# Layer 0 experts: one factor spread kept per set of eight woven experts, the SiLU multiplied by it on GpSimd, five weight groups in flight, and shorter VectorE preparation

## The chip, the cores and the metric

The program runs on the 8 cores of one Trainium2 chip. Every core runs the same instructions on its own 256 tokens (128 partitions by two tiles). The time is that of the device in microseconds, for the slowest core. The kernel before took 657.5 us in the median of three runs (654.81 to 657.89).

Engines are named as in the profile: PE is TensorE's matmul and PEld its weight load, DVE is VectorE, ACT is ScalarE, POOL is GpSimd, SP is SyncE, which issues the DMAs. A trailing q (PEq, SPq) is an engine's sequencer.

## The reference, cut to what matters

The model has four layers, each with an attention and a feed-forward part. The change is in the feed-forward part of layer 0, a mixture of 32 experts of hidden width 176 with the six best experts of each token, and shared experts of width 352:

```python
combine = combine.at[jnp.arange(T)[:, None], topk_i].add(topk_w)   # [T, 32], six non-zero a row

def body(acc, ew):
    wg_e, wu_e, wd_e, w_e = ew
    h = jax.nn.silu(x @ wg_e) * (x @ wu_e)
    return (acc + h @ wd_e * w_e[:, None], None)
routed, _ = jax.lax.scan(body, jnp.zeros_like(x), (wg, wu, wd, combine.T))
shared = jax.nn.silu(x @ swg) * (x @ swu) @ swd
return (routed + shared).reshape(b, s, d)
```

The other work that the change touches prepares weights of later layers: an int8-like rounding of layer 2's keys and values (`clip(round(x / s), -127, 127) * s` with `s` the largest magnitude over 127), and the block format of layer 3's weights (32 values share an exponent, `clip(q, -6, 6)`).

## The kernel before, in words

**The stage.** `l0_ffn` has two parts. The first (`l0f_route`) normalizes the tokens, finds the six best experts and leaves `weightT`, the 32 factors of every token in three bfloat16 parts (96 rows by 256 tokens). The second (`l0f`) computes all experts densely. Their hidden rows are laid one after the other, 32 x 176 = 5632 routed and 352 shared ones, and cut into NB = 47 blocks of 128 rows (the last has 96); RB = 44 blocks are routed. Two blocks make a group, and the weights of a group (512 KB of gate and up columns in `l0f_up`, 256 KB of down rows in `l0f_down`) are loaded together into a ring of RING = 4 places.

**A block** goes like this. PE computes the gate product into PSUM `ps_g` and the up product into `ps_u` (`ups`, L1122: each is two float32 products, which the trace counts as four matmuls of 256 columns). For a routed block it also multiplies `expert_of` by `weightT` (L1126, one bfloat16 matmul of 256 columns): a matrix of ones and zeros that says which expert each of the block's 128 rows belongs to, so the result is that expert's factor for every token, spread over the rows. ACT applies SiLU to `ps_g` (L1153, into `half`). DVE multiplies `half` by the up product (L1165) and by the spread factor (L1168, into `hid`); in the three shared blocks the second one is a multiplication by a gate scalar (L1170). PE then multiplies `hid` by the down rows and accumulates in `ps_y` (`downs`, L1134, four matmuls). The program of PE is `ups(b)`, a piece of preparation, `downs(b - LAG)` with LAG = 2. The gate matmuls of block b wait until DVE has made `hid` of block b - 2 (DEPTH = 2 PSUM buffers).

**Work ahead.** The class `Ahead` lays pieces of the preparation of layers 1, 2 and 3 between the blocks, in an order written out in tables of block numbers: on PE the key projections (L697) and sums (L710); on ACT sums of magnitudes (L822), ternary rounding (L804, L808, L811) and value rounding (L775, L781); on DVE the largest value (L859), a clip of the values (L867), rounding of the keys in four pieces (`round_keys`, L884 to L905, eight times) and the block format in six pieces (`round_mx`, L538 to L942, six times). The rounded results are turned by DMA transposes into `KT`, `V`, `l3f_up` and `l3f_down`. Every engine does these pieces in its own program order, after its own part of block b.

**SP** takes one step for each later group: wait until `downs` of the blocks in the ring place are done, issue the transposes that are due (`turns`, which wait for DVE or ACT to have made the rounded values), issue the two loads of the next group, and then loads for later layers (`sync`, some with waits of their own). At the end of the stage SP waits for the last transposes.

**Staging.** Each part is a `Block`: all engines begin it together. Before a part GpSimd clears the semaphores of the part before it (L70). GpSimd has no other work in the second part of the stage. `expert_of` is built by ACT at the start of the program (L428).

Of the kernel before, what the change touches and what calls it, by code (L numbers as in the profile page):

```python
# [598 lines left out]
class Ahead:  # L599
# [4 lines left out]
    def __init__(self, nc, a, env, sb):  # L604
# [5 lines left out]
        self.work, self.shared = sb("work", [P, MX_WIDE]), sb("shared", [P, 3, MX_WIDE // MX_BLOCK])  # L610
        self.v_top, self.v_inv = sb("v_top", [P, 2]), sb("v_inv", [P, KD])
        self.keys, self.k_scale, self.k_inv = sb("keys", [P, NT, D]), sb("k_scale", [P, NT, L2_HEADS]), sb("k_inv", [P, NT, L2_HEADS])
# [135 lines left out]
    def scalar(self, act, b):  # L748
# [5 lines left out]
        for o, first in enumerate(ROUND_VALUES_AT):  # L754
            if b - first in (3, 4):
                self.shift_values(act, o, b - first - 3)
            elif b - first in (6, 7):
                self.whole_values(act, o, b - first - 6)
# [18 lines left out]
    def whole_values(self, act, o, half):  # L777
        act.wait_ge(self.sem["v_clipped"], o + 1)
# [90 lines left out]
    K_LINKS = (3, 3, 3, 2)  # L869

    def round_keys(self, dve, u, part):
# [6 lines left out]
        heads = self.keys[:].rearrange("p n (h d) -> p (n h) d", d=L2_HEAD)  # L878
# [1927 lines left out]
```

## Time and profile before

| | |
|---|---|
| median of three runs | 657.5 us (654.81 to 657.89) |
| profiled execution, time | 650.66 us |
| its span (slowest core, core 1) | 649.0 us |
| spans of all cores | 639.8 to 649.0 us |
| PE busy | 514.6 us (79% of the span) |
| DVE busy | 464.3 us (72%) |
| ACT busy | 359.9 us (55%) |
| POOL busy | 55.0 us (8%) |
| HBM read | 51.57 MB |
| the expert part (`l0f`) | 182.6 to 349.5 us of the span |

Busy time counts an engine's instructions without the register, branch, semaphore and DMA-issuing ones. Matmuls overlap, so the sum of their durations exceeds PE's busy time. In a row of groups, the numbers after the bar are the busy time in us, the mean duration of one in ns, and then the idle time of that engine just before them with what ended it. PEclk is the TensorE clock that was granted, as a share of 2.4 GHz.

### The profile page before, as it was taken

To read this page: it belongs to the slowest core of one execution; us is meant where nothing else is said; L and a number is where in the kernel's file an instruction comes from. 1 tells how busy PE (TensorE), PEld (TensorE's weight loads), DVE (VectorE), ACT (ScalarE), POOL (GpSimd) and SP (SyncE) were. 2 spreads that over 40 slices of the span, in tenths; PEclk is the share of its full clock that TensorE was granted. 3 is DMA by queue.
4 is the path that set the end of the run, shared out by engine and by line. 5 is a ranking of instruction groups with operands and counts; after the bars stand their busy time and mean duration, and the time that the engine had idled before them with its cause. 6 is when DMAs were issued, how large, how long until landed. Compare 5 with 4: busy or idle time off the path is not lost. (4 is left out here: it accounts for less than half of the span.)

```text
span 649.0 us, 9414 instructions; the slowest of 8 cores (639.8 to 649.0 us)
## 1 busy us (share of the span) xinstructions
PE 514.6 (79%) x2996; PEld 358.9 (55%) x2996; DVE 464.3 (72%) x1182; ACT 359.9 (55%) x843; POOL 55.0 (8%) x96
## 2 busy tenths in 40 slices
PE   0899999997899888899987849958788755697733
PEld 0688888885478766788766538512222222364512
DVE  4577777775469999899894735488888854765365
ACT  6577777774375158426533524588888861542321
POOL 1122222220100000000001341000000000000000
PEclk9999999997999999899999869965555555698975
DMA  8502222360646947986962055049899893000000
GB/s 233 206 2 98 98 98 98 108 201 0 148 139 177 231 128 197 253 187 145 274 147 50 1 181 123 26 90 163 164 164 152 159 151 73 0 2 2 0 1 16
DMA packets 130657, 76.04 MB, mean 117 GB/s; under 512 B 100560, under 2 KB 126256, under 8 KB 129456
## 3 DMA queue, kind: packets, MB, share of 16 engines
q1 hardware_dynamic: 130608, 75.44, 48.0%
q8 instruction: 24, 0.39, 0.2%
q14 instruction: 25, 0.20, 0.1%
HBM read 51.57 MB, written 0.26 MB: 80 GB/s over the span
## 5 line engine op out<-in xcount | busy, mean ns | idle before, releaser
L2119 ACT ACTIVATE l2x_r<-l2x_ps_s,l2x_shift,l2x_q_scale 128x512 int16<-128x512 f32 (+1 forms) x96 | 87.2, 915 | 15.8 <-DVE l2x_shift L2150 14.5
L2134 DVE TENSOR_REDUCE l2x_top<-l2x_ps_s 128x1 f32<-128x512 f32 (+1 forms) x96 | 79.7, 863 | 14.2 <-PE l2x_ps_s L2086 13.9
L2086 PE MATMUL l2x_ps_s<-KT,l2x_QT 64*128 64x512 bf16 x128 | 66.8, 599 | 24.0 <-ACT l2x_r L2119 21.8
L1122 PE MATMUL l0f_ps_g<-HT,l0f_up 128*128 128x256 f32 (+1 forms) x188 | 49.7, 387 | 16.0 <-DVE l0f_hid L1168 10.3
L319 PE MATMUL l0x_ps<-l0x_w_buf,l0x_xs 128*128 128x256 f32 (+1 forms) x256 | 51.7, 347 | 8.3 <-ACT l0x_xs L448 6.5
L1153 ACT ACTIVATE l0f_half<-l0f_ps_g 128x256 f32<-128x256 f32 (+1 forms) x47 | 17.8, 380 | 65.1 <-PE l0f_ps_g L1122 65.1
L319 PEld LDWEIGHTS l0x_ps<-l0x_w_buf,l0x_xs 128*128 128x128 f32 x256 | 41.9, 202 | 14.5 <-issue 5.7
L1122 PE MATMUL l0f_ps_u<-HT,l0f_up 128*128 128x256 f32 (+1 forms) x188 | 48.8, 383 | 0.0
L1122 PEld LDWEIGHTS l0f_ps_g<-HT,l0f_up 128*128 128x128 f32 (+1 forms) x188 | 34.0, 189 | 26.2 <-issue 8.7
L1134 PE MATMUL l0f_ps_y<-l0f_down,l0f_hid 128*128 128x256 f32 (+1 forms) x188 | 48.1, 379 | 0.0
L386 ACT ACTIVATE l0x_normal<-l0x_ps,l0x_shift,l0x_rstd 128x128 f32<-128x128 f32 x96 | 37.0, 456 | 10.4 <-DVE l0x_shift L471 10.4
L2086 PEld LDWEIGHTS l2x_ps_s<-KT,l2x_QT 64*128 64x128 bf16 x128 | 10.3, 104 | 57.6 <-ACT l2x_r L2119 54.1
L1122 PEld LDWEIGHTS l0f_ps_u<-HT,l0f_up 128*128 128x128 f32 (+1 forms) x188 | 35.8, 191 | 5.0
L1134 PEld LDWEIGHTS l0f_ps_y<-l0f_down,l0f_hid 128*128 128x128 f32 (+1 forms) x188 | 33.0, 190 | 7.0
L299 POOL TENSOR_TENSOR l0x_rstd<-l0x_var,minus_half 128x3 f32<-128x3 f32 x32 | 27.2, 850 | 108.7 <-DVE l0x_var L464 108.7
L458 DVE BATCH_NORM_STATS2 l0x_stats<-l0x_ps 128x6 f32<-128x128 f32 x96 | 22.1, 286 | 19.4 <-PE l0x_ps L319 15.0
L365 PE MATMUL l0x_ps<-l0x_p_buf,l0x_cat 128*128 128x256 f32 x128 | 33.7, 408 | 1.5 <-DVE l0x_cat L142 1.5
L2099 PEld LDWEIGHTS l2x_ps_o<-V,l2x_rT 128*128 128x128 f16 x512 | 16.2, 105 | 28.7 <-issue 28.7
L365 PEld LDWEIGHTS l0x_ps<-l0x_p_buf,l0x_cat 128*128 128x128 f32 x128 | 24.1, 198 | 6.7 <-DVE l0x_cat L142 1.9
L1165 DVE TENSOR_TENSOR l0f_half<-l0f_half,l0f_ps_u 128x256 f32<-128x256 f32 (+1 forms) x47 | 19.7, 420 | 10.4 <-PE l0f_ps_u L1126 4.5
L2099 PE MATMUL l2x_ps_o<-V,l2x_rT 128*128 128x16 f16 x512 | 19.0, 175 | 5.9 <-DMA l2x_rT<-l2x_r 5.9
L399 ACT ACTIVATE l0x_qT<-l0x_ps,small 128x256 f32<-128x256 f32 x32 | 18.0, 564 | 9.6 <-PE l0x_ps L332 9.6
(465 smaller groups left out, 1065.7 us busy)
## 6 DMA issues: line engine op xcount, KB each, us to landing
l0f_up<-in_l0f_up SPq DMA_DIRECT2D x23, 512.0 KB, 5.4
l0x_w_buf<-in_l_w SPq DMA_DIRECT2D x8, 1024.0 KB, 6.7
l0f_down<-in_l0f_down SPq DMA_DIRECT2D x23, 256.0 KB, 5.7
l0x_p_buf<-in_l_p SPq DMA_DIRECT2D x8, 512.0 KB, 8.2
l3x_wo<-in_l3x_o SPq DMA_DIRECT2D x1, 2048.0 KB, 14.3
CT<-in_ctxT SPq DMA_DIRECT2D x1, 1792.0 KB, 23.1
l1f_up<-in_l1f_upT SPq DMA_DIRECT2D x1, 1024.0 KB, 10.4
l1f_up<-in_l1f_gateT SPq DMA_DIRECT2D x1, 1024.0 KB, 13.5
```

What stands on the lines that cost most here:

```text
L299: nc.gpsimd.tensor_tensor(rstd[:, of(att)], var[:, of(att)], env.minus_half[:, of(att)], ALU.pow).then_inc(g("rstd_made"), 1)
L319: ins = mm(ps_ab[:, att, j:j + cnt, :], xs[:, LIN.index(lin), k, tile(m)], w[:, k, s0:s0 + cnt, :], start=(k == 0), stop=(k == KD - 1))
L365: ins = mm(ps_y[:, n, :], cat[:, m % DEPTH, c, :], p_buf[:, grp % RING, c, :], start=(m == 0 and c == 0), stop=(m == UNITS - 1 and c == 2 ...
L386: ins = nc.scalar.activation(normal[:, m % DEPTH, j, :], ps_ab[:, att, c, :], ACT.Identity, scale=rstd[:, j:j + 1], bias=shift[:, j:j + 1])
L458: nc.vector.bn_stats(stats[:, att * NORMS + c, :], ps_ab[:, att, c, :]).then_inc(g("counted"), 1)
L1122: ins = nc.tensor.matmul(ps, up[:, i % RING, 2 * k + w, j * P:j * P + r], HT[:, k, :], start=(k == 0), stop=(k == KD - 1))
L1134: ins = nc.tensor.matmul(ps_y[:, n, :], hid[0:r, s, n * P:(n + 1) * P], down[0:r, i % RING, j, :], start=(b == 0 and n == 0), stop=(b == N ...
L1165: nc.vector.tensor_tensor(half[0:r, s, :], half[0:r, s, :], ps_u[0:r, s, 0, :], ALU.mult).then_inc(half_made, 1)
L2086: ins = nc.tensor.matmul(bank_of(bank, width)[:, c:c + L2_BANK], QT[rows, h // PAIR, n * P:(n + 1) * P], KT[rows, h // PAIR, first + c:fir ...
L2099: ins = nc.tensor.matmul(ps_o[:, n, of_group * HD:(of_group + 1) * HD], rT[:, m % TURNS_OUT, t, :].bitcast(F16), V[:, t, h * HD:(h + 1) * ...
L2119: nc.scalar.activation(r[:, m % TURNS_OUT, first:first + width], bank_of(bank, width), ACT.Exp, scale=q_scale[:, n, h:h + 1], bias=shift[: ...
L2134: nc.vector.tensor_reduce(top[:, m % DEPTH, k:k + 1], bank_of(bank, width), AX.X, ALU.max).then_inc(topped, 1)
```

## The change

- **Woven columns.** The host lays the routed hidden rows in another order. Eight experts make a set, and a block of 128 rows holds 16 rows of each of them. All 11 blocks of a set (OF_SET = 44 / 4) then have the same map from row to expert, so `expert_of` shrinks from 5632 to 512 columns, and PE computes the spread factor once per set (4 times) instead of once per block (44 times). DVE copies it from PSUM to `share` in SBUF.
- **GpSimd** gets a program in the second part: for each routed block it multiplies `half` (after SiLU) by `share` in place, 44 times. DVE is left with one multiplication per block, `half` by the up product into `hid`; the shared blocks take one SCALAR_TENSOR_TENSOR in place of two instructions.
- **Deeper buffers.** RING 4 to 5 (the fifth group is loaded in the routing part), `half` and `ps_u` 2 to 3, `hid` 3 to 4, LAG 2 to 3. The gate matmuls of block b wait for SiLU of block b - 2, the up matmuls for `hid` of block b - 3.
- **SP** issues a group's loads ahead of the transposes of its step, and takes the transposes up to two blocks earlier (TURNS_EARLY = 2). Some load and value steps in the tables move by 1 to 4 blocks (MX_LOAD_AT 12 to 16, L2F_LOADS_AT 8 to 10, L1X_LOADS_AT 34 to 36).
- **Less preparation on DVE.** Keys: the product with the inverse scale is written as int16, which takes the place of the two rounding and clipping instructions, and the third bfloat16 part is written by the subtraction itself. Values: the clip is gone. Block format: the second rounding step writes `mx` in bfloat16, and the two limits are applied there, with bfloat16 limits. This also moves the wait for the earlier transposes of `mx` from the sixth piece to the fourth.

```diff
-SUMS_AT, TOTALS_AT = (0, 2, 5, 16, 26, 36), (6, 28, 38)
+SUMS_AT, TOTALS_AT = (0, 2, 5, 16, 26, 37), (6, 28, 39)
-L2F_LOADS_AT, MX_LOAD_AT, MX_SECOND_AT, L1X_LOADS_AT = (8, 20, 32), 12, 2, 34
+L2F_LOADS_AT, MX_LOAD_AT, MX_SECOND_AT, L1X_LOADS_AT = (10, 20, 32), 16, 2, 36
...
-            dve.wait_ge(g["v_shifted"], 2 * (o + 1))
-            v = self.stage[:, o, :]
-            ts(v, v, ROUND + 127.0, ROUND - 127.0, ALU.min, ALU.max).then_inc(g["v_clipped"], 1)
...
-            link(tt(heads, heads, wide(self.k_inv), ALU.mult))
-            link(ts(self.keys[:], self.keys[:], ROUND, -ROUND, ALU.add, ALU.add))
-            link(ts(self.keys[:], self.keys[:], 127.0, -127.0, ALU.min, ALU.max))
+            link(tt(whole, heads, wide(self.k_inv), ALU.mult))
...
-            link(tt(heads, heads, cuts[:, :, 1, :], ALU.subtract))
-            nc.vector.tensor_copy(cuts[:, :, 2, :], heads).then_inc(g["parts_made"], 1)
+            tt(cuts[:, :, 2, :], heads, cuts[:, :, 1, :], ALU.subtract).then_inc(g["parts_made"], 1)
...
         elif part == 3:
-            link(nc.vector.scalar_tensor_tensor(out=x, in0=work, scalar=-MX_W_ROUND, in1=x, op0=ALU.mult, op1=ALU.add))
-        elif part == 4:
-            link(nc.vector.tensor_tensor(split(x), split(x), high, ALU.min))
-        else:
             if i > 0:
                 dve.wait_ge(g["mx_turned"], self.MX_TURNS[i])
...
+        elif part == 4:
+            link(nc.vector.tensor_tensor(split(mx), split(mx), high, ALU.min))
+        else:
+            nc.vector.tensor_tensor(split(mx), split(mx), least, ALU.max).then_inc(g["mx_made"], 1)
...
-    RING = 4
+    RING = 5
...
-            HID, LAG = 3, 2
+            HALF, HID, LAG, TURNS_EARLY = 3, 4, 3, 2
...
                         sp.wait_ge(down_made, done)
-                        ahead.turns(sp, done - GROUP + 1, done + 1)
                         load_weights(sp, i)
+                        ahead.turns(sp, done - GROUP + 1 + TURNS_EARLY if i > RING else 0, done + 1 + TURNS_EARLY)
                         ahead.sync(sp, done)
...
-                        if b < RB:
-                            ins = nc.tensor.matmul(ps_u[:, s, 1, :], expert_of[:, b * P:(b + 1) * P], weightT[:], start=True, stop=True)
+                        if b % OF_SET == 0 and b < RB:
+                            ins = nc.tensor.matmul(ps_u[:, s, 1, :], expert_of[:, b // OF_SET * P:(b // OF_SET + 1) * P], weightT[:], start=True, stop=True)
...
+                @block.gpsimd
+                def _(pool):
+                    for b in range(RB):
+                        pool.wait_ge(share_made, b // OF_SET + 1)
+                        pool.wait_ge(silu_made, b + 1)
+                        nc.gpsimd.tensor_tensor(half[:, b % HALF, :], half[:, b % HALF, :], share[:], ALU.mult).then_inc(half_made, 1)
...
+                        if b % OF_SET == 0 and b < RB:
+                            dve.wait_ge(up_made, b + 1)
+                            if b > 0:
+                                dve.wait_ge(half_made, b)
+                            nc.vector.tensor_copy(share[:], ps_u[:, s, 1, :]).then_inc(share_made, 1)
+                        if b < RB:
+                            dve.wait_ge(half_made, b + 1)
...
-                        nc.vector.tensor_tensor(half[0:r, s, :], half[0:r, s, :], ps_u[0:r, s, 0, :], ALU.mult).then_inc(half_made, 1)
-                        dve.wait_ge(half_made, b + 1)
                         if b < RB:
-                            nc.vector.tensor_tensor(hid[:, b % HID, :], half[:, s, :], ps_u[:, s, 1, :], ALU.mult).then_inc(hid_made, 1)
+                            nc.vector.tensor_tensor(hid[:, b % HID, :], half[:, s, :], ps_u[:, s, 0, :], ALU.mult).then_inc(hid_made, 1)
```

The next two fences stand for DVE, blocks 3 to 6. `l0f_keys` and `k_parts` are the rounding of the keys, `l0f_shared`, `l0f_work` and `l0f_mx` the block format. Before:

```order
L1165 TENSOR_TENSOR l0f_half<-l0f_half,l0f_ps_u 128x256
L1168 TENSOR_TENSOR l0f_hid<-l0f_half,l0f_ps_u 128x256
L890 TENSOR_TENSOR l0f_keys<-l0f_keys,l0f_k_inv 128x512
L891 TENSOR_SCALAR l0f_keys<-l0f_keys 128x512
L892 TENSOR_SCALAR l0f_keys<-l0f_keys 128x512
L1165 TENSOR_TENSOR l0f_half<-l0f_half,l0f_ps_u 128x256
L1168 TENSOR_TENSOR l0f_hid<-l0f_half,l0f_ps_u 128x256
L894 TENSOR_TENSOR l0f_keys<-l0f_keys,l0f_k_scale 128x512
L900 CAST l0f_k_parts<-l0f_keys 128x32x16
L901 TENSOR_TENSOR l0f_keys<-l0f_keys,l0f_k_parts 128x512
```

DVE at the same place now:

```order
L1187 TENSOR_TENSOR l0f_hid<-l0f_half,l0f_ps_u 128x256
L888 TENSOR_TENSOR l0f_whole_keys<-l0f_keys,l0f_k_inv 128x512
L1187 TENSOR_TENSOR l0f_hid<-l0f_half,l0f_ps_u 128x256
L890 TENSOR_TENSOR l0f_keys<-l0f_whole_keys,l0f_k_scale 128x512
L896 CAST l0f_k_parts<-l0f_keys 128x32x16
L897 TENSOR_TENSOR l0f_keys<-l0f_keys,l0f_k_parts 128x512
```

One product of each block and two instructions of the keys are gone; the rest stands in the same order. SP around its wait for the second matrix of the block format (`in_L_ffn_w_down`), where `l0f_up` and `l0f_down` are a group's loads. Before:

```order
L719 DMA_TRANSPOSE V<-l0f_rounded 128x8x128 x2
L971 DMA l0f_up<-in_l0f_up 128x4x256
L974 DMA l0f_down<-in_l0f_down 128x2x256
L638 DMA l0f_stage<-in_l2f_gateT 128x2x1024
L727 DMA_TRANSPOSE l3f_up<-l0f_mx 128x4x128 x2
L971 DMA l0f_up<-in_l0f_up 128x4x256
L974 DMA l0f_down<-in_l0f_down 128x2x256
L722 DMA_TRANSPOSE KT<-l0f_k_parts 128x8x128 x2
L971 DMA l0f_up<-in_l0f_up 128x4x256
L974 DMA l0f_down<-in_l0f_down 128x2x256
L634 DMA l0f_stage<-in_L_ffn_w_down 128x2x1024
```

SP now:

```order
L640 DMA l0f_stage<-in_l2f_gateT 128x2x1024
L975 DMA l0f_up<-in_l0f_up 128x4x256
L978 DMA l0f_down<-in_l0f_down 128x2x256
L975 DMA l0f_up<-in_l0f_up 128x4x256
L978 DMA l0f_down<-in_l0f_down 128x2x256
L724 DMA_TRANSPOSE KT<-l0f_k_parts 128x8x128 x2
L729 DMA_TRANSPOSE l3f_up<-l0f_mx 128x4x128 x2
L975 DMA l0f_up<-in_l0f_up 128x4x256
L978 DMA l0f_down<-in_l0f_down 128x2x256
L636 DMA l0f_stage<-in_L_ffn_w_down 128x2x1024
```

Each step now begins with its loads, and the load of the second matrix, with its wait for DVE, comes two steps later.

## Rows read from the trace of the kernel before

**Rows 1.** The page's first section: busy us, share of the span, instructions
```profile
PE 514.6 (79%) x2996; PEld 358.9 (55%) x2996; DVE 464.3 (72%) x1182; ACT 359.9 (55%) x843; POOL 55.0 (8%) x96
```

**Rows 2.** Windows: start:end, us, busy us of each engine, PEclk, DMA share, GB/s
```profile
182.60:348.80 166.20, 151.47 (x720) 124.89 (x720) 148.83 (x283) 83.56 (x188) 0.00 (x0) 0.99 0.72 178
190.00:200.00 10.00, 10.00 (x49) 8.57 (x48) 9.38 (x24) 6.48 (x21) 0.00 (x0) 1.00 0.48 144
330.00:340.00 10.00, 7.89 (x38) 6.08 (x36) 9.59 (x19) 3.71 (x5) 0.00 (x0) 1.00 0.39 85
264.00:266.00 2.00, 2.00 (x6) 1.64 (x6) 1.23 (x3) 1.03 (x1) 0.00 (x0) 0.50 1.61 90
```

**Rows 3.** Waits of 182.6 to 348: who waited for whom, us, times, longest
```profile
PE l0f_ps_g L1122 <- DVE l0f_hid L1168: 10.3, 11, 1.7
PE l0f_ps_g L1122 <- DMA l0f_down<-in_l0f_down: 4.3, 2, 2.6
```

**Rows 4.** Timeline of PE: start, us, instruction (two steady blocks; the stretch behind a wait)
```profile
269.46 1.03 PE L1134 MATMUL l0f_ps_y<-l0f_down,l0f_hid 128*128 128x256 f32 x4
271.19 1.03 PE L1122 MATMUL l0f_ps_u<-HT,l0f_up 128*128 128x256 f32 x4
272.05 0.27 PE L1126 MATMUL l0f_ps_u<-l0f_weightT,expert_of 96*128 96x256 bf16 x1
272.16 1.03 PE L1134 MATMUL l0f_ps_y<-l0f_down,l0f_hid 128*128 128x256 f32 x4
264.00 2.92 PE L697 MATMUL l0f_ps_ahead<-l0f_w_k,CT 128*128 128x256 f32 x8
188.25 1.89 PE L697 MATMUL l0f_ps_ahead<-l0f_w_k,CT 128*128 128x256 f32 x8
203.97 1.84 PE L710 MATMUL l0f_ps_ahead<-l0f_w_sums,ones 128*128 128x3 f32 x16
```

**Rows 5.** Groups of DVE from 182.6 to 348, by shape
```profile
L1168 DVE TENSOR_TENSOR l0f_hid<-l0f_half,l0f_ps_u 128x256 f32<-128x256 f32 x44 | 18.5, 421 | 1.5
L1170 DVE TENSOR_SCALAR l0f_hid<-l0f_half,gates 128x256 f32<-128x256 f32 x2 | 0.7, 353 | 0.1
L891 DVE TENSOR_SCALAR l0f_keys<-l0f_keys 128x512 f32<-128x512 f32 x8 | 3.4, 427 | 0.3
L867 DVE TENSOR_SCALAR l0f_stage<-l0f_stage 128x2048 f32<-128x2048 f32 x2 | 2.4, 1220 | 0.0
L930 DVE TENSOR_TENSOR l0f_stage<-l0f_stage,l0f_shared 128x1024 f32<-128x1024 f32 x4 | 4.9, 1222 | 0.1
L901 DVE TENSOR_TENSOR l0f_keys<-l0f_keys,l0f_k_parts 128x512 f32<-128x512 f32 x8 | 5.5, 692 | 0.3
```

**Rows 6.** The same view of the whole span: a bfloat16 product, and GpSimd's operations
```profile
L141 DVE TENSOR_TENSOR l0x_yb<-l0x_yb,l0x_pow 128x512 bf16<-128x512 bf16 x16 | 6.8, 425 | 0.5
L1814 POOL CAST l1f_up_whole<-l1f_up 128x256 fp32r<-128x256 f32 x16 | 6.0, 400 | 14.8 <-issue 14.8
L1255 POOL TENSOR_TENSOR l1x_keys<-l1x_kT,l1x_head_mask 128x512 f32<-128x512 f32 x4 | 4.0, 1042 | 0.0
```

**Rows 7.** Timeline: GpSimd and DVE beside each other, and DVE without it
```profile
6.49 0.74 DVE L178 TENSOR_SCALAR l0x_h<-X,l0x_first_mv,l0x_first_rstd 128x256 f32<-128x256 f32 x2 [0.90 <-POOL l0x_first_rstd L174]
168.66 1.80 POOL L666 MEMSET l0f_k_parts<- 128x2048 bf16 x1
168.74 2.25 DVE L178 TENSOR_SCALAR l0f_route_h<-X,l0f_route_norm_mv,l0f_route_norm_rstd 128x256 f32<-128x256 f32 x2 [3.24 <-POOL l0f_route_norm_rstd L174]
...
363.30 4.04 POOL L1255 TENSOR_TENSOR l1x_keys<-l1x_kT,l1x_head_mask 128x512 f32<-128x512 f32 x4
364.52 0.69 DVE L1464 TENSOR_TENSOR l1x_scores<-l1x_bank,l1x_top 128x512 f32<-128x512 f32 x1
```

**Rows 8.** Timeline of SP at the last load of the routing part, and of PE's start
```profile
180.07 1.28 SPq L974 DMA_DIRECT2D l0f_down<-in_l0f_down  x1
182.65 1.10 PE L1122 MATMUL l0f_ps_g<-HT,l0f_up 128*128 128x256 f32 x4 [1.35 <-PEq L998]
```

**Rows 9.** Timeline of SP around the wait for the second matrix
```profile
232.08 0.61 SPq L974 DMA_DIRECT2D l0f_down<-in_l0f_down  x1
244.14 0.37 SPq L634 DMA_DIRECT2D l0f_stage<-in_L_ffn_w_down  x1
```

More of the change, by code:

```diff
@@ L754, in scalar @@
         for o, first in enumerate(ROUND_VALUES_AT):
[L755 to L758, printed above, removed]
+            if b - first in (4, 5):
+                self.shift_values(act, o, b - first - 4)
+            elif b - first in (7, 8):
+                self.whole_values(act, o, b - first - 7)
     def copy_values(self, act, ps, i):
@@ L777, in whole_values @@
     def whole_values(self, act, o, half):
-        act.wait_ge(self.sem["v_clipped"], o + 1)
+        act.wait_ge(self.sem["v_shifted"], 2 * o + half + 1)
         if o > 0:
@@ L877, in round_keys @@
         wide = lambda v: flat(v).unsqueeze(2).to_broadcast([P, NT * L2_HEADS, L2_HEAD])
-        heads = self.keys[:].rearrange("p n (h d) -> p (n h) d", d=L2_HEAD)
+        heads, whole = (v[:].rearrange("p n (h d) -> p (n h) d", d=L2_HEAD) for v in (self.keys, self.whole_keys))
         cuts = self.parts[:, :, :, 0:L2_PARTS * L2_HEAD].rearrange("p n h (a d) -> p (n h) a d", d=L2_HEAD)
@@ L913, in round_mx @@
         blocks = MX_WIDE // MX_BLOCK
-        low, high, least = (self.shared[:, j, :].unsqueeze(2).to_broadcast([P, blocks, MX_BLOCK]) for j in range(3))
+        low, high, least = (v.unsqueeze(2).to_broadcast([P, blocks, MX_BLOCK]) for v in (self.shared[:, 0, :], self.limits[:, 0, :], self.limits[:, 1, :]))
+        mx = self.mx[:]
+        by_row, by_column = (lambda v: v.rearrange("p (r k q) -> p k r q", k=KD, q=P)), (lambda v: v.rearrange("p (k r q) -> p k r q", k=KD, q=P))
         x, work = self.places[self.MX_PLACE[i // 2]][:, i % 2 * MX_WIDE:(i % 2 + 1) * MX_WIDE], self.work[:]
@@ L922, in round_mx @@
         elif part == 1:
-            mx_limits(nc, link, *(self.shared[:, j, :] for j in range(3)), MX_W_LARGEST)
+            of_block = lambda v: v if i >= 4 else v.rearrange("p (k r b) -> p r k b", k=KD, b=P // MX_BLOCK)
+            low_in = self.shared[:, 0, :] if i >= 4 else self.shared[:, 0, :].rearrange("p (r k b) -> p r k b", k=KD, b=P // MX_BLOCK)
+            link(nc.vector.tensor_scalar(self.shared[:, 0, :], self.shared[:, 0, :], 0.25, 2.0 ** -126, ALU.mult, ALU.max))
+            nc.vector.tensor_scalar(of_block(self.limits[:, 0, :]), low_in, MX_W_LARGEST, None, ALU.mult)
+            nc.vector.tensor_scalar(of_block(self.limits[:, 1, :]), low_in, -MX_W_LARGEST, None, ALU.mult)
             link(nc.vector.tensor_tensor(split(work), split(work), low, ALU.max))
@@ L1101, in _ @@
                         sp.wait_ge(down_made, done)
-                        ahead.turns(sp, done - GROUP + 1, done + 1)
                         load_weights(sp, i)
+                        ahead.turns(sp, done - GROUP + 1 + TURNS_EARLY if i > RING else 0, done + 1 + TURNS_EARLY)
                         ahead.sync(sp, done)
-                    for i in range(GROUPS, GROUPS + RING):
-                        done = (i - RING + 1) * GROUP
-                        ahead.turns(sp, done - GROUP + 1, done + 1)
+                    ahead.turns(sp, done + 1 + TURNS_EARLY, NB + GROUP)
                     ahead.turns_end(sp)
```

75 lines of the change are left out of this document (42 added, 33 removed).

## The prediction

> **What bounds the kernel now.** I read the page first: PE is the busiest engine with 79% of the span, and DVE follows with 72% [rows 1]. These are averages over stages, so next I cut the span at the expert part. In its 166.2 us PE is busy for 151.5 us and DVE for 148.8 us, ACT for half and GpSimd not at all [rows 2]. Two engines near 90% can be a bound each, and the slices of 10 us tell which: in the slices from 190 to 340 us DVE's busy time hardly moves (9.38 us in one of the first, 9.59 us in the last), while PE's falls from 10.00 to 7.89 us [rows 2]. An engine that does 24 short instructions in 9.38 us with some 0.03 us between each two has no time left. So DVE sets the pace over most of the part. The waits say the same: the gate matmuls waited 11 times, 10.3 us in all, for DVE's `hid`, and two times, 4.3 us, for a weight load [rows 3].
>
> **What PE needs at least.** Two steady blocks stand behind each other: down, gate and up matmuls and the spread, from 269.46 to 272.16 us, 2.70 us; the spread alone is 272.16 - 272.05 = 0.11 us of it, each of the three others 0.86 [rows 4]. So 47 blocks x 2.59 = 121.7 us, 44 spreads x 0.11 = 4.8, eight key projections x 1.72 (1.89 less the overlap of the last matmul, as in the other groups) = 13.8, three sums x 1.70 = 5.1 [rows 4]: 145.4 us. The part lasts 166.2 us, so 20.8 us are lost: 14.6 us in the two waits, about 2 us in the stretch behind the second DMA wait, where the granted clock was 0.50, that is 1.2 GHz, after PE had stood [rows 2] and a key projection took 2.92 us instead of 1.89 [rows 4], and the remaining 4 us in refilling the pipeline after 13 waits (0.3 us each).
>
> **The change, part by part.**
>
> *PE.* 40 of 44 spreads go: 40 x 0.11 = -4.4 us. All of it is on the path once PE is the bound. Floor after: 141.0 us.
>
> *DVE, removed.* 44 products x 0.421 = 18.5 us; in three shared blocks 0.353 each, 1.1; keys, three instructions of 0.427 eight times, 10.2; the clip of the values, 2.4 [rows 5]. Added: four copies of `share`, at most 0.42 each, 1.7. Net -30.5, so 148.8 becomes 118.3 us; with 0.035 us between 220 instructions about 126 us. Block format: the instructions stay as many, but two of six now work on bfloat16. No row shows a bfloat16 product with a broadcast operand. A plain bfloat16 product of 512 takes 0.425 us [rows 6], a float32 one 0.692 [rows 5], and a float32 one of 1024 1.222 [rows 5]. So the gain lies between nothing and 12 x (1.22 - 0.69) = 6.4 us. I take nothing, since the broadcast operand is the nearest thing to the float32 row. The int16 result I cost like the float32 one (0.69, nothing either way).
>
> *GpSimd.* No row shows a float32 product of 128x256 there. A cast of that size takes 0.400 us, a product of twice the size 1.042 [rows 6], so one is 0.40 to 1.04 us and I take 0.55. 44 x 0.55 = 24 us in 150: no bound by itself, and its latency of 0.55 us lies in the two blocks (5 us) that LAG 3 and three `half` buffers give. What matters is what it does to DVE. While a GpSimd memset of 1.80 us ran, two DVE instructions took 2.25 us that take 0.74 elsewhere: DVE stood until GpSimd was done [rows 7]. Beside GpSimd's own products, a DVE product that reads PSUM kept its 0.69 us [rows 7]. `hid` reads PSUM and should be safe, but about 70 us of the 118 are instructions with SBUF operands only (per key unit 3.6 us, per block-format unit 6.9 us, from the sizes of rows 5). Bounds: from nothing, if only memsets collide, to 44 x 1.04 = 46 us, if each product stops DVE for its whole length. I take 0.25 us a product (a bit under half of them collide, for 0.55 us), 11 us. DVE then needs about 137 us, and PE 141 us.
>
> The Trainium skill ("SBUF — State Buffer", section "SBUF: two separate sides") says that GpSimd and a VectorE instruction with two SBUF inputs or in a two-port mode exclude each other for a whole instruction. By that rule GpSimd would also wait up to a whole DVE instruction, and DVE would come to about 141 us, level with PE; the forecast would be worse by some 3 us. The trace agrees for the two-port kind; for two SBUF inputs no row here shows it.
>
> *Waits for `hid`.* With DVE just under PE and one more block of slack, the 10.3 us and most of their 11 refills (3 us) go, but not all. DVE's load is uneven: from block 8 to 15 I count 11.3 + 13.9 us for pieces and `hid` (durations as in rows 5) plus 3 of gaps and collisions, against 24 for PE. At the four set borders DVE also waits for the matmul, copies, and waits for GpSimd, about 1 us each. I leave 6 us of 13.3: -7.3 us.
>
> *DMA.* SP stood from 232.7 to 244.1 us before the load of the second matrix, and the group loads behind it came late [rows 9]; both DMA waits of PE follow within 17 us. Now that wait comes behind a load and two steps later, and there is a fifth place. The DMA engines are busy for 0.72 of the part [rows 2], which becomes 0.80, so some jams stay. Of 4.3 + 2 us for the waits and the slow clock I leave 1.5: -4.8 us.
>
> *Start.* The fifth group adds two DMA issues to the routing part. SP's last issue there ends at 181.35 us, and the expert part starts at 182.65 [rows 8]. If all engines must arrive, SP comes later by these two issues: as little as 1.2 us (two free issues, of 0.6 as in rows 9) and as much as 5 us while the queue is full. Below nothing is excluded, as only work is added here. I take +2 us. The shorter `expert_of` copy ends long before ACT is needed: nothing. GpSimd's semaphore clearing moves ahead of its first product and is over before the first SiLU and `share`: nothing.
>
> *Wait moved in the block format.* It now stands two blocks earlier and behind it are queued that unit's piece and the next blocks' `hid`. The transposes are issued two blocks earlier as well, so I cost it at nothing; without that cover it is about 1 us for each of five units.
>
> **Sum.** -4.4 - 7.3 - 4.8 + 2 = -14.5 us. On the profiled execution: 650.7 - 14.5 = 636 us. The runs' median lies 6.8 us above that execution, and I keep this offset: 657.5 - 14.5 = 643 us. Later parts are unchanged.
>
> **Rivals.**
>
> A. *DVE stays the bound through collisions.* If each product costs DVE its full 0.55 us, DVE needs 126 + 24 = 150 us and the uneven load adds some 5: 155 against 166.2, so -9 with the start's 2 us, 648 us. For it: DVE runs SBUF-only instructions for 60% of its time, one behind the other, so a GpSimd product that waits for one of them is followed by one that wants the same. Against: DVE products with PSUM operands ran undisturbed.
>
> B. *The weights come late anyway.* With the part at 150 us the loads need 178 x 166 / 150 = 197 GB/s with jams where matrices and transposes meet. If the DMA waits stay or grow by 2 us, and a slow-clock stretch of 2 us follows again, the sum is -14.5 + 6.8 = -8 us, 650 us. For it: 1.61 of DMA share around 265 us [rows 2]. Against: five places, loads first.
>
> C. *Everything opens up.* The bfloat16 limits take 0.69 us, collisions are rare, `hid` waits vanish and the start costs 1 us: -4.4 - 12 - 6 + 1 = -21, 636 us.
>
> D. *Slower.* GpSimd's product takes about 1.04 us like its larger one and DVE and GpSimd run strictly in turn: 126 + 46 = 172 us on DVE against 166.2, plus 2 at the start: +8, 665 us. It decides from a product that costs DVE over 0.9 us a block (40 us in 44). For it: only the stall behind the memset. Against: the cast of the same size takes 0.40.
>
> E. *The preparation's gain doesn't show*, as PE's wait was really for something between ACT and PE. Then only the spreads go: -4.4 + 2, 655 us. Against: DVE is full in nearly every slice.
>
> **Chances.** Forecast 0.42, A 0.18, B 0.12, C 0.16, D 0.06, E 0.06. The range of 634 to 654 us takes in A, B and nearly all of C and leaves out D and E. About 3.3 us (0.5%) is what a measurement can tell from no change: faster by more 0.88, within 0.06, slower 0.06.
>
> **What would show it.** The expert part should take 150 to 153 us, with DVE busy near 118 us plus what collisions lengthen, DVE's SBUF-only products above 0.69 and 1.22 us in the mean, `hid` at 0.42, a GpSimd product of 0.5 to 0.7 us, PE's busy time up to 95%, the steady block at 2.59 us, PE's start about 2 us later after SP's last issue, and the longest DMA wait under 1.5 us. The prediction is wrong if GpSimd's product runs near 1 us, if PE still waits over 8 us for `hid`, or if PE waits for loads longer than before.

## The result, and the profile after

The changed kernel takes 636.71 us in the median of four runs (633.52 to 643.59), the kernel before on the same chip 657.6 us in the median of four (654.81 to 657.89). The ratio is 0.9676 with a 95% interval of 0.9634 to 0.9718: 20.9 us faster in the medians, where 14.5 us were forecast (643 us, range 634 to 654). Beside another set of runs later it was 639.22 us against 656.75 us, ratio 0.9716 (0.9669 to 0.9763). In some executions the cores of one die run at a lower granted clock and take longer; the ratios leave such runs out (here the one of 643.59 us), and the tables below such cores (2 and 3 of run b2, with 176 us).

| | before | after |
|---|---|---|
| median | 657.6 us | 636.7 us |
| profiled execution | 650.66 us | 635.37 us |
| its span (core 1) | 649.0 us | 633.7 us |
| expert part on core 1, first gate matmul to the end of the last addition | 166.8 us | 142.5 us |
| expert part, the cores' median | 163.8 us | 142.7 us |

A median over the eight cores is the fourth of them in order, here and below.

The page's first section after: busy us, share of the span, instructions. It answers to [rows 1].

```profile
PE 512.3 (81%) x2956; PEld 363.0 (57%) x2956; DVE 440.4 (70%) x1113; ACT 355.1 (56%) x843; POOL 94.3 (15%) x140
```

PE has 40 instructions fewer and DVE 69; DVE's busy time fell by 23.9 us and GpSimd's rose by 39.3. The windows of the expert part, to be read against [rows 2] (start:end, us, busy us of the engines, PEclk, DMA share, GB/s):

```profile
183.10:324.90 141.80, 141.75 (x680) 124.32 (x680) 124.43 (x215) 82.69 (x188) 39.28 (x44) 1.00 0.81 203
190.00:200.00 10.00, 10.00 (x48) 8.81 (x47) 9.49 (x21) 7.10 (x24) 2.31 (x4) 1.00 0.24 68
300.00:310.00 10.00, 10.00 (x55) 9.01 (x54) 9.54 (x16) 3.45 (x12) 2.81 (x3) 1.00 1.03 257
```

On core 1 PE is busy in 141.75 of 141.80 us, at the full granted clock: the part runs at PE's floor, for which the prediction worked out 141.0 us. The two kinds of waits of [rows 3], 10.3 and 4.3 us, have no successor for the gate matmuls. What is left of waits in the part, with GpSimd's own (who waited for whom, us, times, longest):

```profile
POOL l0f_half L1166 <- ACT l0f_half L1158: 73.5, 33, 6.9
POOL l0f_half L1166 <- DVE l0f_share L1177: 32.8, 4, 15.7
DVE l0f_share L1177 <- PE l0f_ps_u L1131: 5.4, 1, 5.4
DVE l0f_hid L1187 <- POOL l0f_half L1166: 4.3, 6, 0.8
PE l0f_ps_g L1127 <- PEq L1002: 2.3, 1, 2.3
```

GpSimd stands mostly for ACT's results, and DVE waits for GpSimd only 4.3 us in all. PE's steady block, from its timeline (start, us, instruction), answers to [rows 4]:

```profile
265.74 1.03 PE L1127 MATMUL l0f_ps_g<-HT,l0f_up 128*128 128x256 f32 x4
266.60 1.03 PE L1127 MATMUL l0f_ps_u<-HT,l0f_up 128*128 128x256 f32 x4
267.47 1.03 PE L1139 MATMUL l0f_ps_y<-l0f_down,l0f_hid 128*128 128x256 f32 x4
268.33 1.03 PE L1127 MATMUL l0f_ps_g<-HT,l0f_up 128*128 128x256 f32 x4
```

From gate to gate it is 268.33 - 265.74 = 2.59 us, where it was 2.70 with the spread. The groups of GpSimd and DVE in the part (shapes, count | busy us, mean ns | idle before), against [rows 5] and [rows 6]:

```profile
L1166 POOL TENSOR_TENSOR l0f_half<-l0f_half,l0f_share 128x256 f32<-128x256 f32 x44 | 39.3, 898 | 106.4 <-ACT l0f_half L1158 73.5 <-DVE l0f_share L1177 32.8
L1187 DVE TENSOR_TENSOR l0f_hid<-l0f_half,l0f_ps_u 128x256 f32<-128x256 f32 x44 | 18.5, 420 | 6.1 <-POOL l0f_half L1166 4.3 <-DVE late L927 0.7
L940 DVE TENSOR_TENSOR l0f_mx<-l0f_mx,l0f_limits 128x1024 bf16<-128x1024 bf16 x6 | 8.2, 1361 | 0.1
L938 DVE TENSOR_TENSOR l0f_mx<-l0f_mx,l0f_limits 128x1024 bf16<-128x1024 bf16 x6 | 7.4, 1234 | 0.1
L888 DVE TENSOR_TENSOR l0f_whole_keys<-l0f_keys,l0f_k_inv 128x512 int16<-128x512 f32 x8 | 5.9, 739 | 0.0
L896 DVE CAST l0f_k_parts<-l0f_keys 128x512 bf16<-128x512 f32 x8 | 3.8, 478 | 0.3
L1177 DVE COPY l0f_share<-l0f_ps_u 128x256 f32<-128x256 f32 x4 | 1.7, 424 | 5.5 <-PE l0f_ps_u L1131 5.4
```

`hid`, which reads PSUM, kept its 0.42 us. The others are a little longer than their sizes in [rows 5]: 0.739 against 0.685 to 0.692, 0.478 against 0.427. How GpSimd and DVE meet is seen in the timeline of one block:

```profile
245.70 1.28 POOL L1166 TENSOR_TENSOR l0f_half<-l0f_half,l0f_share 128x256 f32<-128x256 f32 x1 [1.62 <-ACT l0f_half L1158]
245.71 0.69 DVE L890 TENSOR_TENSOR l0f_keys<-l0f_whole_keys,l0f_k_scale 128x512 f32<-128x512 int16 x1
246.43 0.84 DVE L896 CAST l0f_k_parts<-l0f_keys 128x512 bf16<-128x512 f32 x1
...
248.03 1.23 DVE L927 SCALAR_TENSOR_TENSOR late<-l0f_work,late 128x1024 f32<-128x1024 f32 x1
248.05 1.79 POOL L1166 TENSOR_TENSOR l0f_half<-l0f_half,l0f_share 128x256 f32<-128x256 f32 x1 [1.07 <-ACT l0f_half L1158]
```

Undisturbed, GpSimd's product takes 0.73 us (0.723 at the least). The two that met a DVE product with two SBUF inputs took 1.28 and 1.79 us, each ending 0.58 us after that one's end, and the cast behind the first, which takes 0.43 alone, took 0.84. The two engines take turns.

**Where the time came from.** For each core I take the starts of the same instructions in each stage. The table gives the cores' medians, and for three stages all cores.

| us | before | after |
|---|---|---|
| routing part, normalized tokens to the first gate matmul | 13.9 | 13.9 |
| expert part | 163.8 | 142.7 |
| layer 1 attention | 31.5 | 31.5 |
| layer 1 feed-forward | 21.0 | 21.3 |
| layer 2, both | 164.4 | 165.3 |
| layer 3 attention | 51.2 | 51.2 |
| routing part as above, cores 0 to 7 | 13.9 on each | 13.9 14.9 14.4 13.9 15.0 13.9 13.9 13.9 |
| expert part, cores 0 to 7 | 163.7 166.8 164.5 163.8 163.8 164.2 163.8 167.2 | 142.4 142.5 142.7 143.8 143.2 142.6 144.7 144.7 |
| layer 3 attention, cores 0 to 7 | 50.2 50.3 51.2 52.5 51.3 50.3 51.2 51.2 | 58.0 58.1 50.9 50.8 51.2 50.8 51.8 58.1 |

All of the gain is in the expert part, 21.1 us in the median and 24.3 us on core 1. The profiled execution gained only 15.3 us because three cores, the slowest one among them, took 58 us and not 50 to 51 for layer 3's attention, far behind the change: on core 1 that gave 7.8 us back (50.3 to 58.1).

PE's waits for weights did not set the time on most cores before. On core 6 they were these, and its part took 163.7 us, as long as the cores of run b2 below, which have no such wait at all:

```profile
PE l0f_ps_g L1122 <- DMA l0f_down<-in_l0f_down: 2.5, 2, 1.3
```

Cores 0, 3 and 4 waited 1.1 to 2.5 us for weights and took 163.7 or 163.8 too. Only the cores with 4.3 and 5.3 us of such waits (1 and 7) took 3.0 and 3.4 us longer than the median.

### The profile page after: what moved, and what is told of

Its sections match the earlier page's. It is cut to its first block and busy times, and to the rows that moved or that the text cites. A ratio compares the mean times of both kernels' runs of the same rounds, so it can differ in the third digit from the quotient of the medians.

```text
span 633.7 us, 9338 instructions; the slowest of 8 cores (619.7 to 633.7 us)
## 1 busy us (share of the span) xinstructions
PE 512.3 (81%) x2956; PEld 363.0 (57%) x2956; DVE 440.4 (70%) x1113; ACT 355.1 (56%) x843; POOL 94.3 (15%) x140
## 5 line engine op out<-in xcount | busy, mean ns | idle before, releaser
L2153 DVE TENSOR_REDUCE l2x_top<-l2x_ps_s 128x1 f32<-128x512 f32 (+1 forms) x96 | 79.8, 864 | 14.5 <-PE l2x_ps_s L2105 14.2
L2105 PE MATMUL l2x_ps_s<-KT,l2x_QT 64*128 64x512 bf16 x128 | 68.3, 613 | 23.0 <-ACT l2x_r L2138 20.7
L319 PE MATMUL l0x_ps<-l0x_w_buf,l0x_xs 128*128 128x256 f32 (+1 forms) x256 | 51.2, 344 | 9.3 <-ACT l0x_xs L448 6.5
L1166 POOL TENSOR_TENSOR l0f_half<-l0f_half,l0f_share 128x256 f32<-128x256 f32 x44 | 39.3, 898 | 106.4 <-ACT l0f_half L1158 73.5
L1127 PE MATMUL l0f_ps_g<-HT,l0f_up 128*128 128x256 f32 (+1 forms) x188 | 48.3, 379 | 2.3 <-PEq L1002 2.3
L1127 PEld LDWEIGHTS l0f_ps_g<-HT,l0f_up 128*128 128x128 f32 (+1 forms) x188 | 35.4, 189 | 7.4 <-issue 2.5
L1139 PEld LDWEIGHTS l0f_ps_y<-l0f_down,l0f_hid 128*128 128x128 f32 (+1 forms) x188 | 35.4, 190 | 4.9
```

Of the source, the lines that this page charges most:

```text
L319: ins = mm(ps_ab[:, att, j:j + cnt, :], xs[:, LIN.index(lin), k, tile(m)], w[:, k, s0:s0 + cnt, :], start=(k == 0), stop=(k == KD - 1))
L1127: ins = nc.tensor.matmul(ps, up[:, i % RING, 2 * k + w, j * P:j * P + r], HT[:, k, :], start=(k == 0), stop=(k == KD - 1))
L1139: ins = nc.tensor.matmul(ps_y[:, n, :], hid[0:r, s, n * P:(n + 1) * P], down[0:r, i % RING, j, :], start=(b == 0 and n == 0), stop=(b == N ...
L1166: nc.gpsimd.tensor_tensor(half[:, b % HALF, :], half[:, b % HALF, :], share[:], ALU.mult).then_inc(half_made, 1)
L2105: ins = nc.tensor.matmul(bank_of(bank, width)[:, c:c + L2_BANK], QT[rows, h // PAIR, n * P:(n + 1) * P], KT[rows, h // PAIR, first + c:fir ...
L2153: nc.vector.tensor_reduce(top[:, m % DEPTH, k:k + 1], bank_of(bank, width), AX.X, ALU.max).then_inc(topped, 1)
```

## The experiments

The number that decides is the duration of the expert part on each core, since the kernel's time also has the 7 to 8 us of layer 3 in it, which some cores lose and others don't. The same kernel, profiled twice (after and e0), gave medians 0.7 us apart and single cores up to 9 us apart, so differences of 1 us in this table mean nothing. The last column is the time of the profiled execution.

| run | what is undone or done | expert part, median (least to most) | kernel |
|---|---|---|---|
| before | | 163.8 (163.7 to 167.2) | 650.7 |
| after | | 142.7 (142.4 to 144.7) | 635.4 |
| e0 | after, once more | 143.4 (142.4 to 151.8) | 638.6 |
| e1 | VectorE multiplies by share | 149.9 (149.9 to 151.6) | 636.7 |
| e2 | preparation as before | 155.4 (154.8 to 156.8) | 649.2 |
| e3 | buffers and LAG as before | 148.7 (147.0 to 152.1) | 642.8 |
| e4 | four groups, SP's order and tables as before | 160.6 (157.7 to 164.0) | 652.1 |
| e4a | five groups, SP's order and tables as before | 151.6 (150.3 to 155.6) | 646.7 |
| e4b | four groups, SP as now | 145.9 (144.9 to 150.5) | 637.7 |
| e5 | spread matmul in each block | 147.7 (146.9 to 150.9) | 640.5 |
| b1 | before, with the shorter preparation alone | 158.7 (156.6 to 161.5) | 651.6 |
| b2 | before, with SP's order and tables alone | 163.8 (163.7 to 163.8) | 659.7, with cores 2 and 3 |

### e1: the product on VectorE

```diff
-                        nc.gpsimd.tensor_tensor(half[:, b % HALF, :], half[:, b % HALF, :], share[:], ALU.mult).then_inc(half_made, 1)
...
+                            dve.wait_ge(silu_made, b + 1)
+                            nc.vector.tensor_tensor(half[:, s, :], half[:, s, :], share[:], ALU.mult).then_inc(half_made, 1)
```

> The changed kernel, but VectorE does the 44 products of SiLU and share itself (GpSimd has none). Theory 1 (the expert part runs at TensorE's pace because VectorE's load fell below TensorE's 141 us): VectorE goes from 124 us busy to 124 - 5 + 44 x 0.42 = 137 us, with gaps 147 us, so the part takes 147 to 150 us instead of 142.5, and the kernel 5 to 8 us more than the changed one. Theory 2 (the deeper buffers and the fifth group did it, VectorE's load did not matter any more): no difference, within 2 us. Theory 3 (collisions of GpSimd with VectorE cost as much as the offload gives): equal or up to 3 us faster.

The part took 149.9 us on nearly every core, 7.2 us more than after: theory 1. The whole kernel does not show it: its profiled execution took 636.71 us, 1.3 more than that of after, where 5 to 8 were expected. No core of e1 had the long layer 3, and three of after had. So the gain of this piece is measured in the part, and not for the kernel. The window of core 0's part:

```profile
177.40:327.30 149.90, 144.90 (x680) 123.29 (x680) 137.76 (x259) 82.69 (x188) 0.00 (x0) 1.00 0.78 189
```

DVE is busy for 137.8 us, near the 137 worked out ahead of the run, and PE has lost its full occupation. GpSimd's help is worth 7 us of the part although its product takes 0.73 us against DVE's 0.42 and the engines stand in each other's way.

### e2: the preparation as before

The class `Ahead` of the kernel before in the changed kernel: `K_LINKS = (3, 3, 3, 2)`, the clip and the steps of the values around it, and the block format in float32.

> The changed kernel with the preparation on VectorE as before (three more instructions a key unit, the clip of the values, the block format in float32). Theory 1: VectorE needs 124 + 12.6 = 137 us, with gaps 146, and uneven load adds a little: part 146 to 150 us, kernel 4 to 8 us more than the changed one. Theory 2: no difference within 2 us.

155.4 us, 12.7 more than after, above the 146 to 150 us of theory 1; the kernel took 13.9 us more, where 4 to 8 were expected. PE's waits on core 0:

```profile
PEld l0f_ps_u L1129 <- DVE l0f_hid L1189: 13.7, 13, 2.1
PE l0f_ps_u L1129 <- DVE l0f_hid L1189: 8.5, 10, 1.7
```

The waits for `hid` are back. DVE's busy time on core 0 grew from 125.7 us to 140.3, by 14.6 (12.6 of work, and longer collisions), and the part by 12.7. In e1 it grew by 12.1 us and the part by 7.2 only. So most of what DVE gets on top shows at once, although its mean load lies under PE's, and it shows more where it is heaped up in the pieces of preparation than where it is spread over all blocks. I had counted on the difference (about 10 us with the gaps) as room, and little of it is. That the load of the blocks is uneven while the buffers hold three blocks only is the likely reason; no run shows it by itself.

### e3: the buffers as before

```diff
-            HALF, HID, LAG, TURNS_EARLY = 3, 4, 3, 2
+            HALF, HID, LAG, TURNS_EARLY = 2, 3, 2, 2
```

> The changed kernel with the buffers of before: two half and ps_u, three hid, LAG 2. Theory 1: VectorE's mean load is unchanged and below TensorE's, so only uneven blocks cost: 1 to 4 us more. Theory 2 (the slack did it): the waits of the gate or up matmuls for hid come back, 8 to 13 us more.

148.7 us, 6.0 more than after, between the two expectations (the kernel: 642.8 us, some 7 more). Deeper buffers are worth some 6 us, but do not explain the gain alone. On core 0, PE's loads waited 5.7 us in eight times for `hid`, and DVE 7.8 us for GpSimd's products instead of 4.3: with a block less of slack GpSimd's latency shows as well.

### e4, e4a, e4b: the fifth group and SP's order

```diff
-    RING = 5
+    RING = 4
...
-                        load_weights(sp, i)
-                        ahead.turns(sp, done - GROUP + 1 + TURNS_EARLY if i > RING else 0, done + 1 + TURNS_EARLY)
+                        ahead.turns(sp, done - GROUP + 1, done + 1)
+                        load_weights(sp, i)
```

Together with the load tables of before, and the last transposes issued as before, this is e4. e4a keeps RING = 5, e4b changes only the first line. SP's order and the load tables were always changed together, so no run tells them apart.

> The changed kernel with four weight groups, SP's steps in the old order (transposes ahead of loads, not early) and the load tables of before. If the fifth group and SP's order removed the DMA waits: 4 to 7 us of waits for l0f_up or l0f_down and a stretch at the low clock come back, less 1 us at the start of the part. If a faster VectorE alone removed them (SP waits for VectorE's results): 1 us faster to 2 us slower.

160.6 us, 17.9 more than after: over twice the upper expectation, and nearly the time of the kernel before (163.8), though DVE's work was the light one. The waits on core 0:

```profile
PEld l0f_ps_g L1129 <- DMA l0f_down<-in_l0f_down: 17.8, 9, 5.1
DVE l0f_k_parts L896 <- DMA KT<-l0f_k_parts: 16.4, 5, 5.9
PE l0f_ps_g L1129 <- DMA l0f_down<-in_l0f_down: 14.4, 8, 4.7
```

DVE stood 16.4 us for the transposes of the keys and PE 14.4 us for weights; no wait of PE for `hid` is in the list. What SP issues, and when, now set the pace.

> The changed kernel with SP's old order (transposes ahead of loads, not early) and the old load tables, but with five weight groups. Run e4 (both undone) took 160.6 us for the expert part in the median of the cores, the changed kernel 142.7. If the fifth group is what covers the loads: 143 to 147 us. If SP's order is: 155 to 160 us, with PE waiting for l0f_down and VectorE for the transposes of the keys.

> The changed kernel with four weight groups and everything else, SP's new order too. If the fifth group is what covers the loads: expert part 150 to 158 us with waits for l0f_down; PE starts about 1 us earlier after the routing part. If SP's order is: 143 to 147 us.

e4a: 151.6 us (8.9 more than after), between the two cases. With five groups PE waits for weights only 0.3 us on core 5, but DVE still waits for transposes:

```profile
DVE l0f_k_parts L896 <- DMA KT<-l0f_k_parts: 7.4, 4, 3.8
PE l0f_ps_u L1129 <- DVE l0f_hid L1189: 4.5, 5, 1.7
PE l0f_ps_g L1129 <- DMA l0f_down<-in_l0f_down: 0.3, 1, 0.3
```

e4b: 145.9 us, 3.2 more than after (on core 5, where it took 150.5, PE waited 5.9 us for weights). In one table, the expert part in us:

| | SP as before | SP as now |
|---|---|---|
| four groups | 160.6 (e4) | 145.9 (e4b) |
| five groups | 151.6 (e4a) | 142.7 (after) |

SP's order and tables are worth 14.7 us with four groups and 8.9 with five, the fifth group 9.0 us with SP as before and 3.2 with SP as now. Each covers part of what the other does, and together they are worth 17.9. The way from the normalized tokens to PE's start took 13.9 us on every core of the five profiles with four groups (before, e4, e4b, b1, b2). With five groups it was 13.9 on most cores and up to 2.5 us more on the others (three of eight after, up to 15.0; 16.4 at the most, in e2). So the expected 1 us is not a cost of each core.

### b1 and b2: one part of the change on the kernel before

> The kernel before with the shorter preparation on VectorE alone (keys, values, block format). VectorE loses 12.6 us of 148.8. If VectorE's load is the bound of the part (163.8 us in the median of the cores): 151 to 155 us. If SP's late loads take its place: 158 to 162 us, with PE's waits for l0f_down up from 4 to 8 us or more.

> The kernel before with SP's new order and load tables alone (four groups, since a fifth does not fit beside the wide expert_of). If VectorE is the bound of the part: 158 to 161 us from 163.8, only the DMA waits and the slow stretch behind them go. If late transposes were what held VectorE: 150 to 156 us.

b1: the shorter preparation alone gives 5.1 us of the 12.6 it takes off DVE (158.7 us), in the range expected if SP's late loads take over. The sign that went with it came in part: PE's waits for weights were 3.3 to 5.4 us on the eight cores, not 8 or more. On core 5 they were 5.4 us, those for `hid` 5.4 us, and the transposes held DVE for 2.4 us.

b2: SP's order and tables alone give nothing in the median, 163.8 us, where 158 to 161 or 150 to 156 were expected. They removed the DMA waits, and `hid` took their place on PE (core 4):

```profile
PE l0f_ps_g L1120 <- DVE l0f_hid L1166: 13.0, 13, 1.7
PEld l0f_ps_g L1120 <- DVE l0f_hid L1166: 8.6, 7, 2.1
```

What they do is even the cores: before, these took 163.7 to 167.2 us; in b2 the six that are counted took 163.7 or 163.8. That is DVE's pace, shown by taking the DMA waits away. The same edit that is worth nothing here is worth 8.9 us in the changed kernel, and 14.7 with four groups.

### e5: the spread in each block

```diff
-                        if b % OF_SET == 0 and b < RB:
+                        if b < RB:
                             ins = nc.tensor.matmul(ps_u[:, s, 1, :], expert_of[:, b // OF_SET * P:(b // OF_SET + 1) * P], weightT[:], start=True, stop=True)
```

> The changed kernel with the spread matmul in each of the 44 routed blocks (40 results are not read). If TensorE sets the pace of the part: 40 x 0.11 = 4.4 us more, 147 us. If VectorE does: under 1 us more.

147.7 us, 4.3 to 5.0 more than the two profiles of after: the 4.4 us of 40 matmuls, and PE is the bound. The fastest cores say the same, 146.9 against 142.4.

The single undoings (e1 7.2, e2 12.7, e3 6.0, e4 17.9, e5 4.3 to 5.0) add to over 48 us, more than twice the 21.1 that the change gained. Each is what the finished kernel loses without that piece, and not a share of the gain.

### e0 and e6: the 7.5 us in layer 3

> The changed kernel unchanged, for a second profile beside the next run. In its first profile three of eight cores began layer 3's attention at 1.2 GHz and took 58 us for it instead of 51; the kernel before had none. If that comes from the change, again two to four cores take 57 us or more and the others 50 to 52. If it is a chance of the moment at which TensorE's clock falls and rises, the number of such cores will be another, between none and three. Expert part 142 to 144 us on each core.

Three cores again took 57.5 to 58.1 us for layer 3's attention, two of them other ones than in the first profile (0, 3 and 5 instead of 0, 1 and 7). By the expectation this speaks for the change as the cause, but the counts below do not settle it. The expert part was 142.4 to 145.9 us on seven cores, not 142 to 144 on each, and 151.8 on the eighth. Over all profiles such cores were: before 0 of 8, after 3 and 3, e1, e3 and e4 0, e2 1, e4a 2, e4b 2, e5 2, b1 1, b2 1. So two variants of the kernel before have such cores too, and three of the changed kernel have none. What separates them is the granted clock, in the windows of core 1 of the first profile after:

```profile
531.90:536.90 5.00, 0.35 (x3) 0.01 (x1) 4.86 (x7) 2.65 (x4) 0.00 (x0) 0.71 0.00 0
536.90:544.30 7.40, 5.80 (x32) 3.40 (x32) 4.67 (x11) 4.44 (x7) 0.00 (x0) 0.50 0.00 0
544.30:554.30 10.00, 9.87 (x38) 8.12 (x39) 3.41 (x17) 1.11 (x3) 1.58 (x5) 0.50 0.00 1
```

PE stands for some 5 us at the rounding of layer 2's hidden values, the clock falls to 0.50 (1.2 GHz) and stays there through the first 10 us of layer 3, in which PE is full. The fall itself is no mark of the change or of these cores: behind that pause the clock was 0.50 on all eight cores of both kernels. On the eight cores of before and on five of after the clock was back at 1.00 at least 2 us ahead of layer 3, and on cores 0, 1 and 7 of after it was not back in the first 10 us of it. Run e6 fills that pause:

```diff
                 for n in range(NT):
                     up(n)
+                for _ in range(20):
+                    nc.tensor.matmul(ps_fill, upT[:, 0, 0:P], upT[:, 0, 0:512], start=True, stop=True)
```

> The changed kernel with 20 bfloat16 matmuls of 512 columns, whose result is not read, in the 4.7 us in which TensorE waits for the rounded hidden values of layer 2's feed-forward part. If standing still there is what lets the granted clock fall ahead of layer 3: the clock stays at 1.00 through the last products of that part and at the start of layer 3's attention, every core takes 50 to 51 us for it, layer 2's feed-forward part ends 2 us sooner, and the kernel is 3 to 8 us faster than the changed one. If the clock falls for another reason: no difference, or 1 to 4 us slower.

The same stretch on core 6 of e6:

```profile
540.70:545.20 4.50, 4.50 (x21) 2.02 (x20) 4.36 (x6) 2.75 (x4) 0.00 (x0) 0.95 0.00 0
545.20:551.50 6.30, 3.96 (x33) 2.12 (x31) 4.43 (x11) 4.28 (x7) 0.00 (x0) 1.00 0.00 0
551.50:561.50 10.00, 9.57 (x54) 6.67 (x54) 4.94 (x21) 2.36 (x7) 1.58 (x5) 1.00 0.00 1
```

On the seven other cores the clock was 1.00 when the added matmuls began and stayed there; on core 6 it had been 0.50 and came up during them. All eight cores took 50.7 to 51.9 us for layer 3's attention. That the pause lets the clock fall is shown. That filling it ends the slow start in layer 3 fits this one profile, but e1, e3 and e4 had no such core either, without the filling. From the transposes behind the pause to layer 3 it took 10.1 us in the median instead of 11.0, so 0.9 us less where 2 were expected. A gain of the whole kernel is not shown: the ratios of e6 and after to the kernel before, 0.9673 (0.9617 to 0.9729) and 0.9716 (0.9669 to 0.9763), overlap.

## Why the prediction was right or wrong, point by point

The forecast of 643 us was 6.3 us above the median, inside its range, and 636 us for the profiled execution was off by 0.6 us. The second agreement is luck. The sum has 16.5 us of gain in the expert part (14.5 and the 2 of the start), and core 1 gained 24.3; layer 3's attention, for which the prediction expected no change, took 7.8 of that back. The sign for the part missed: 150 to 153 us, against 142.5. The sum took 12.1 of PE's 20.8 lost microseconds away and left 8.7; what was left is 142.5 - 141.75 = 0.8 us.

- **The bound before.** Right. DVE set the pace: with the DMA waits gone the part stayed at 163.8 us (b2), with DVE's work alone cut it shrank by 5.1 (b1). That is under half of the 12.6 us cut, as the weights and the transposes come next.
- **PE's floor and the spread, -4.4 us.** Right in size: 4.3 to 5.0 (e5), block 2.59, and PE was busy for 141.75 us against a floor of 141.0. The forecast had it busy up to 95%; it was full.
- **DVE's sum.** Forecast 118 us busy plus 11 us of collisions, measured 124.4. Without GpSimd, e1 has 137.8 - 18.7 for its 44 products = 119.1, of which 0.7 is the last addition, so the 118 was right. The copy took 0.424 us and bfloat16 with broadcast limits gained nothing (1.23 and 1.36 us), both as chosen. The three shared instructions took 0.478 us each, where two of 0.42 and 0.353 had been.
- **GpSimd.** Its product takes 0.73 us and not the 0.55 I took; inside the bounds. The collisions lengthen DVE's instructions by less than forecast: beside the same groups in e1, where GpSimd is idle, core 1's take 5.8 us more, or 0.13 us a product instead of 0.25. GpSimd's own take 44 x (0.898 - 0.723) = 7.7 us more. DVE also waits for GpSimd's products, 4.3 us in six times; the prediction had such waits at the four set borders only. Together DVE loses 10.1 us, near the 11 that the sum had for collisions alone. The rule of the Trainium skill ("SBUF — State Buffer", "SBUF: two separate sides") that two SBUF inputs collide too, which no row of before showed, is seen in the timeline after (1.28 and 1.79 us for GpSimd's product beside such DVE products, 0.73 alone).
- **Waits for `hid`, -7.3 us.** This term was mis-sized. I left 6 us; 0.3 us are left (one wait of a load). All of the 13.3 us went. The margin under PE is still thinner than the mean load says: 12.1 us more on DVE cost 7.2 (e1), 14.6 more cost 12.7 (e2).
- **DMA, -4.8 us.** The step that failed is to price SP's change by the waits of the trace before. Before, most of those waits cost nothing, as cores with up to 2.5 us of them were as fast as cores with none (b2). On core 1 itself the waits and the slow clock, 6.3 us in the sum, made the part 3.0 us longer than b2's. With DVE fast, four groups and SP as before, the weights and the transposes hold the part at 160.6 us (e4). SP's order and tables are worth 0 us alone, 8.9 us in company, and 17.9 together with the fifth group. I also never priced DVE's waits for the transposes of the keys: 16.4 us in e4. Rival B named weights that come late, at 2 us.
- **Start, +2 us.** Oversized: on core 1 PE's start came 14.9 us after the normalized tokens instead of 13.9, so 1.0 us, a little under the lower bound of 1.2, and on five of eight cores it came no later at all. SP's last issue of that part ended at 182.66 us instead of 181.35 [rows 8].
- **One core for all.** I worked on core 1, the slowest. Its part took 3.0 us more than the median core's, with 4.3 us of waits for weights, where six others had 1.1 to 2.6. So part of what I called typical was its own.
- **Wait moved in the block format, 0 us.** Right: after, no wait of DVE for a transpose of `mx` is in the part on any core.
- **The offset of 6.8 us** between the profiled execution and the median did not carry over: it was 1.3 us after. The profile of before had no core in the slow stretch of layer 3. Whether its other runs had some is not visible, as only profiled executions have traces.
- **Rivals.** C (636 us: everything opens up) is nearest to the median. Three of its four conditions came: few collisions, no waits for `hid`, 1 us at the start. Its bfloat16 gain did not, so its sum too is met with a wrong term. A and B are refuted for the change as made, B is what e4 turns it into. D is refuted: the product costs DVE 0.13 us, 0.23 with the waits, far from 0.9. E is refuted by e2: without the shorter preparation the part takes 12.7 us more.

**What stays open.** Why the kernel after enters layer 3 slowly on three of eight cores in both profiles and the one before on none. The fall of the clock is explained (e6), but not why it comes back late on some cores; with 0 to 2 such cores in each of the other runs it may be chance. Nor is it known which of SP's order and the load tables does the work, as they were changed together.

## What to carry to other kernels

Where two engines are busy for about 90% of a stage and the DMA engines for 0.7 to 0.8 of it, the gain of an edit can't be read from its own wait: price it in the kernel that has all other edits, because one that is worth nothing alone (163.8 us with and without) was worth 8.9 us once the engine in front of it was quick. A helper engine that collides with the bound engine may still pay: 0.73 us on GpSimd for 0.42 us on VectorE gave 7 us of the stage, since VectorE got rid of 18.7 us of products and lost 10.1 to collisions and waits. Measure a stage by the same instructions on every core, and profile the same kernel twice: here the stage's median came out 0.7 us apart, while one stage far behind it moved the kernel's time by 7 to 8 us.

## What the runs showed of the hardware

- A GpSimd float32 product of 128x256 takes 0.73 us, and it takes turns with DVE instructions that read two SBUF operands: 1.28 and 1.79 us where it met them, and 0.84 us for a cast of 0.43 behind it. A DVE product with one PSUM operand stays at 0.42 us: over the 16 cores of after and e0, 329 of them ran beside a GpSimd product, and none took more than 0.423. Reductions stay at their time as well (0.69 us for 512, 1.22 for 1024). A TENSOR_SCALAR of 128x32, 0.18 us alone, took up to 0.72 beside GpSimd.
- A bfloat16 product with a broadcast bfloat16 operand takes as long as the float32 one (1.22 us for 1024 in e1, where GpSimd is idle), where a plain bfloat16 one of 512 took 0.425 [rows 6].
- Behind the stretch in which TensorE was busy for 0.35 of 5.00 us the granted clock was 0.50, on all eight cores of both kernels. On thirteen of these sixteen it was back at 1.00 ahead of the next stage; on three it was still 0.50 through that stage's first 10 us, in which PE was full. With 20 unused matmuls in that stretch it stayed at 1.00 on seven cores and rose from 0.50 to 1.00 on the eighth.
